# A list scheduler's table re-measured, and VectorE's two-tile steps placed outside GpSimd's

### What does this kernel compute?

```python
# layer 0: mean messages per edge label, then a gated update
agg = einsum('dbmn,bnh->bmdh', mask / (mask.sum(-1) + 1e-8), hid)
out = relu(agg @ Wd.T + bd)
r = sigmoid(out @ Wri.T + hid @ Wrh.T + ...);  z = sigmoid(...)
n = tanh(out @ Wni.T + r * (hid @ Wnh.T + bnh))
x = layernorm((1 - z) * n + z * hid) * gamma + beta
# layer 1, two rounds (1a, 1b); layer 2 alike, with values Wv and output Wo
scores = where(adj == 0, -1e10, (q @ k.T) / sqrt(128))
x = layer_norm(x + softmax(scores) @ x @ Wc.T)
# layer 3: eight heads of 32
h = softmax(where(adj == 0, -inf, q_h @ k_h.T / sqrt(32))) @ v_h
x = layer_norm(x + concat(h) @ Wo + bo)
```

### What was edited?

No instruction, tile or wait is added or removed. The table of durations in `parts_of` gets new numbers. A hand-over delay now depends on the pair of engines and is added where a step is consumed, by `delay`; before, 0.2 us were added to the end of a step for all its consumers, those on its own engine too. In `schedule`, a VectorE step of the kinds in `DVE_PORT` that would start while a GpSimd step of the kinds in `POOL_PORT` runs is now taken to start when that GpSimd step ends. A group that opens a set of PSUM banks for one batch element now keeps the other element's group steps out until the next group, but lets score and transpose tiles in between. The table of urgencies is unchanged.

```diff
-MM, MM_HALF, TURN = 0.217, 0.119, 0.48
+MM, MM_HALF, TURN = 0.232, 0.119, 0.4
+LAG = {("PE", "ACT"): 0.2, ("PE", "DVE"): 0.2, ("PE", "Pool"): 0.25, ("ACT", "PE"): 0.24, ("ACT", "DVE"): 0.14, ("ACT", "Pool"): 0.2,
+       ("DVE", "PE"): 0.23, ("DVE", "ACT"): 0.12, ("DVE", "Pool"): 0.35, ("Pool", "DVE"): 0.1, ("Pool", "PE"): 0.2, ("SP", "PE"): 0.2}
+POOL_PORT = {"affine", "z", "xT"}
+DVE_PORT = {"xt", "x", "more", "wd", "in", "z", "ht"}
...
-    def add(engine, step, us, *needs, lag=0.2):
+    def add(engine, step, us, *needs, lag=0.0):
...
-    add("SP", ("x", b), 2.4, used, lag=2.5)
-    add("SP", ("xT", b), 2.4, used, lag=2.5)
+    add("SP", ("x", b), 0.6, used, lag=4.2)
+    add("SP", ("xT", b), 0.6, used, lag=5.0)
...
-            add("PE", ("xt", layer, b, dt), TURN, ("ACT", ("norm", layer, b)))
+            add("PE", ("xt", layer, b, dt), 0.47, ("ACT", ("norm", layer, b)))
...
-            add("ACT", ("xt", layer, b, dt), 1.33, ("PE", ("xt", layer, b, dt)))
+            add("ACT", ("xt", layer, b, dt), 1.34, ("PE", ("xt", layer, b, dt)))
             add("DVE", ("xt", layer, b, dt), 0.6, ("ACT", ("xt", layer, b, dt)))
-        add("Pool", ("affine", layer, b), 4.6, ("PE", ("xt", layer, b, 1)))
+        add("Pool", ("affine", layer, b), 5.0, ("PE", ("xt", layer, b, 1)))
...
-                add("DVE", ("S",) + ts[n], 0.6, ("PE", ("S",) + ts[n]))
+                add("DVE", ("S",) + ts[n], 0.61, ("PE", ("S",) + ts[n]))
...
-            add("DVE", ("pv", layer, b, ip), 1.8, ("PE", ("pv", layer, b, ip)), ("Pool", ("affine", BEFORE[layer], b)))
-        add("DVE", ("norm", layer, b), 3.3, lag=0.0)
+            add("DVE", ("pv", layer, b, ip), 1.5 if ip else 1.95, ("PE", ("pv", layer, b, ip)), ("Pool", ("affine", BEFORE[layer], b)))
+        add("DVE", ("norm", layer, b), 3.28)
...
+def delay(producer, consumer, lag):
+
+    (pe, p), (ce, c) = producer, consumer
+    if (p[0], c[0]) == ("norm", "norm") and (pe, ce) == ("DVE", "ACT"):
+        return -0.79 if p[1] == "0" else -0.53
+    if (p[0], c[0]) == ("norm", "xt"):
+        return -0.55
+    return lag + (0.0 if pe == ce else LAG.get((pe, ce), 0.2))
...
-            after.setdefault(need, []).append((part[:2], parts[need][3]))
+            after.setdefault(need, []).append((part[:2], delay(need, part[:2], parts[need][3])))
...
-                if order[e] and groups and order[e][-1] == groups[-1] and opens(groups[-1]) not in (None, b):
+                if step[0] not in ("S", "T") and groups and opens(groups[-1]) not in (None, b):
                     continue
...
-            start = max([free[e]] + [end[p] for p in needs])
+            start = max([free[e]] + [end[p] + delay(p, (e, step), parts[p][3]) for p in needs])
+            if e == "DVE" and step[0] in DVE_PORT:
+                start = max([start] + [to for a, to in port[-8:] if a <= start < to])
...
-        end[e, step] = start + us + lag
+        end[e, step] = start + us
+        if e == "Pool" and step[0] in POOL_PORT:
+            port.append((start, start + us))
```

More of the change, by code:

```diff
@@ L86, in norm @@
     def norm(layer):
-        add("ACT", ("norm", layer, b), 0.95, ("DVE", ("norm", layer, b)))
+        add("ACT", ("norm", layer, b), 1.0, ("DVE", ("norm", layer, b)))
     o = b - SLOTS
     used = old("PE", ("ov", o, HEADS - 1, 1))
-    add("SP", ("x", b), 2.4, used, lag=2.5)
-    add("SP", ("xT", b), 2.4, used, lag=2.5)
-    add("Pool", ("lab", b), 1.2, old("PE", ("S", ("3", o, HEADS - 2), NT - 1)), lag=4.0)
-    add("Pool", ("adj", b), 1.2, old("DVE", ("S", ("3", o, HEADS - 1), NT - 1)), lag=4.0)
-    add("DVE", ("label", b), 1.8, ("Pool", ("lab", b)), used)
+    add("SP", ("x", b), 0.6, used, lag=4.2)
+    add("SP", ("xT", b), 0.6, used, lag=5.0)
+    add("Pool", ("lab", b), 0.9, old("PE", ("S", ("3", o, HEADS - 2), NT - 1)), lag=6.0)
+    add("Pool", ("adj", b), 0.9, old("DVE", ("S", ("3", o, HEADS - 1), NT - 1)), lag=6.0)
+    add("DVE", ("label", b), 1.75, ("Pool", ("lab", b)), used)
     add("PE", ("cnt", b), 4 * MM, ("DVE", ("label", b)))
@@ L100, in parts_of @@
     for n in range(NT):
[L101 to L106, removed]
+        add("DVE", ("rc", b, n), 0.81, ("ACT", ("cnt", b)))
+    add("DVE", ("high", b), 0.75, ("PE", ("high", b)))
+    add("ACT", ("x", b), 0.94, ("SP", ("x", b)))
+    add("DVE", ("x", b), 1.15, ("ACT", ("x", b)))
+    add("ACT", ("xT", b), 0.95, ("SP", ("xT", b)), ("PE", ("high", b)))
+    add("Pool", ("xT", b), 2.35, ("ACT", ("xT", b)))
     for ht in range(DT):
@@ L110, in parts_of @@
     for ht in range(DT):
[L111 to L114, removed]
+        add("DVE", ("agg", b, ht), 0.61, ("PE", ("agg", b, ht)), old("SP", ("store", o)))
+        add("ACT", ("agg", b, ht), 0.52, ("DVE", ("agg", b, ht)))
+    add("DVE", ("more", b), 1.22, ("ACT", ("agg", b, 1)))
+    add("DVE", ("bias", b), 0.6, ("Pool", ("adj", b)))
     add("PE", ("more", b), 0.0, ("DVE", ("more", b)))
     add("PE", ("wd", b, 0), 5 * MM, ("DVE", ("more", b)))
-    add("DVE", ("labels", b), 0.05, ("PE", ("wd", b, 0)), lag=0.0)
+    add("DVE", ("labels", b), 0.05, ("PE", ("wd", b, 0)))
     add("PE", ("wd", b, 1), 7 * MM, ("DVE", ("labels", b)))
     for et in range(DT):
-        add("ACT", ("wd", b, et), 1.1, ("PE", ("wd", b, 1)))
-        add("DVE", ("wd", b, et), 0.6, ("ACT", ("wd", b, et)))
+        add("ACT", ("wd", b, et), 1.15, ("PE", ("wd", b, 1)))
+        add("DVE", ("wd", b, et), 0.61, ("ACT", ("wd", b, et)))
     add("PE", ("hn", b, 0), 6 * MM, ("Pool", ("xT", b)))
@@ L124, in parts_of @@
     for et in range(DT):
-        add("ACT", ("hn", b, et), 0.5, ("PE", ("hn", b, et)))
+        add("ACT", ("hn", b, et), 0.57, ("PE", ("hn", b, et)))
     for et in range(DT):
@@ L129, in parts_of @@
         add("PE", ("z", b, et), 12 * MM)
[L130 to L135, removed]
+        add("ACT", ("r", b, et), 0.59, ("PE", ("r", b, et)))
+        add("DVE", ("in", b, et), 1.32, ("PE", ("in", b, et)), ("ACT", ("r", b, et)))
+        add("ACT", ("in", b, et), 0.65, ("DVE", ("in", b, et)))
+        add("Pool", ("z", b, et), 1.24, ("ACT", ("in", b, et)))
+        add("ACT", ("z", b, et), 0.58, ("PE", ("z", b, et)))
+        add("DVE", ("z", b, et), 1.34, ("Pool", ("z", b, et)), ("ACT", ("z", b, et)))
     for ip in range(2):
-        add("PE", ("lt", b, ip), TURN, ("DVE", ("z", b, 1)))
-    add("DVE", ("norm", "0", b), 5.1, ("PE", ("lt", b, 1)), lag=0.0)
+        add("PE", ("lt", b, ip), 0.47, ("DVE", ("z", b, 1)))
+    add("DVE", ("norm", "0", b), 4.99, ("PE", ("lt", b, 1)))
     norm("0")
@@ L142, in transposed @@
         for dt in range(DT):
-            add("PE", ("xt", layer, b, dt), TURN, ("ACT", ("norm", layer, b)))
+            add("PE", ("xt", layer, b, dt), 0.47, ("ACT", ("norm", layer, b)))
         for dt in range(DT):
-            add("ACT", ("xt", layer, b, dt), 1.33, ("PE", ("xt", layer, b, dt)))
+            add("ACT", ("xt", layer, b, dt), 1.34, ("PE", ("xt", layer, b, dt)))
             add("DVE", ("xt", layer, b, dt), 0.6, ("ACT", ("xt", layer, b, dt)))
-        add("Pool", ("affine", layer, b), 4.6, ("PE", ("xt", layer, b, 1)))
+        add("Pool", ("affine", layer, b), 5.0, ("PE", ("xt", layer, b, 1)))
     def split(*step):
-        add("ACT", step, 0.55, ("PE", step))
-        add("DVE", step, 0.63, ("ACT", step))
+        add("ACT", step, 0.58, ("PE", step))
+        add("DVE", step, 0.64, ("ACT", step))
     def tiles(units, us):
@@ L169, in tiles @@
             if n < len(ts):
-                add("ACT", ("S",) + ts[n], 0.71, ("DVE", ("S",) + ts[n]))
+                add("ACT", ("S",) + ts[n], 0.72, ("DVE", ("S",) + ts[n]))
             m = n - lag
@@ L174, in tiles @@
                 h = u[2]
-                add("PE", ("ov", b, h, half), 8 * MM_HALF, ("DVE", ("T", u, 2 * half + 1)),
+                add("PE", ("ov", b, h, half), 1.03, ("DVE", ("T", u, 2 * half + 1)),
                     ("PE", ("ht", b - 1, 3)) if b and h == 0 else None)
-                add("ACT", ("ov", b, h, half), 0.35, ("PE", ("ov", b, h, half)),
+                add("ACT", ("ov", b, h, half), 0.28, ("PE", ("ov", b, h, half)),
                     ("PE", ("ht", b, h // 2 - 1)) if h > 1 else ("PE", ("ht", b - 1, 3)) if b else None)
@@ L181, in tiles @@
                     add("PE", ("ht", b, p), TURN, ("ACT", ("ov", b, h, 1)), ("PE", ("hx", b - 1, 1)) if b and p == 0 else None)
-                    add("ACT", ("ht", b, p), 0.3, ("PE", ("ht", b, p)), ("DVE", ("ht", b, p - 1)) if p else
+                    add("ACT", ("ht", b, p), 0.28, ("PE", ("ht", b, p)), ("DVE", ("ht", b, p - 1)) if p else
                         ("DVE", ("ht", b - 1, 3)) if b else None)
-                    add("DVE", ("ht", b, p), 1.2, ("ACT", ("ht", b, p)),
+                    add("DVE", ("ht", b, p), 1.03, ("ACT", ("ht", b, p)),
                         ("PE", ("hx", b, 0)) if p == 2 else ("PE", ("hx", b - 1, 1)) if b and not p else None)
@@ L215, in parts_of @@
     for n, step in enumerate(order):
```

(20 more changed lines are left out.)

### What did one profiled run look like?

One profiled execution on the slowest core, in us unless ns is written; L12 is line 12 of the kernel. 1 busy time (PEld: TensorE's weight loads), 2 busy tenths in 40 slices (PEclk: granted clock), 3 DMA queues, 4 the chain that ended last, 5 costly groups with the idle time before them and its releaser, 6 DMA issues.

```text
span 2746.5 us, 42067 instructions
## 1 busy us (share of the span) xinstructions
PE 2283.7 (83%) x14104; PEld 1967.7 (72%) x14104; DVE 2199.4 (80%) x5386; ACT 1636.2 (60%) x3454; POOL 514.6 (19%) x248
## 2 busy tenths in 40 slices
PE   3888888887989878888888888888988889888886
PEld 2777776776768767777767777677876778767775
DVE  4687977779877898788886888867888778878786
ACT  3455764567744676447764577544875458745585
POOL 1221112211122121221121211222012220123101
PEclk7999999999999999999999999999999999999998
DMA  5001320013200132001310023200221002210011
GB/s 169 1 1 30 78 56 9 1 34 73 57 8 1 40 75 48 9 1 46 75 43 9 1 48 76 47 1 7 56 70 39 1 15 65 61 32 1 24 47 39
DMA packets 76094, 102.56 MB, mean 37 GB/s; under 512 B 13792, under 2 KB 46560, under 8 KB 75488
## 3 DMA queue, kind: packets, MB, share of 16 engines
q1 hardware_dynamic: 58976, 82.91, 10.6%
q0 software_dynamic: 16896, 16.78, 4.0%
HBM read 57.69 MB, written 8.39 MB: 24 GB/s over the span
## 4 chain that ended last, share of the span: by engine, by line
PE 55%; DVE 32%; ACT 5%; issue 5%; POOL 1%; DMA 1%; SPq 0%; POOLq 0%; DVEq 0%; ACTq 0%
PE group_bank L1189 34%; PE transposed_bank L1195 9%; PE scores_bank L1189 9%; DVE xT_low L1086 5%; DVE probs L1107 3%; DVE probsT_low L1114 3%; DVE ln_stats L943 2%; DVE x_nodes L949 2%; DVE one_over_count L1019 2%; DVE x_nodes L982 2%; PE group_bank L1254 1%; ACT probsT_high L905 1%; DVE ln_newton L975 1%; DVE nan_without_edge L1150 1%; DVE ln_var L968 1%
## 5 line engine op out<-in xcount | busy, mean ns | idle before, releaser
L897 ACT ACTIVATE probs<-probs,negated_row_max 128x512 f32<-128x512 f32 x704 | 509.4, 725 | 191.6 <-DVE negated_row_max L1107 185.8
L1107 DVE CUSTOM_DVE_ANT_0 probs<-scores_bank,mask_bias 128x512 f32<-128x512 f32 x704 | 467.4, 682 | 80.3 <-PE scores_bank L1189 54.8
L1114 DVE TENSOR_TENSOR probsT_low<-transposed_bank,probsT_high 128x512 fp32r<-128x512 f32 x704 | 466.3, 683 | 65.6 <-ACT probsT_high L905 64.3
L1195 PE MATMUL transposed_bank<-identity,probs 128*128 128x128 f32 x2816 | 412.3, 278 | 51.5 <-DVE probsT_low L1114 39.9
L905 ACT CAST probsT_high<-transposed_bank 128x512 fp32r<-128x512 f32 x704 | 394.7, 587 | 90.8 <-PE transposed_bank L1195 84.6
L828 POOL TENSOR_TENSOR x_nodes<-x_nodes,rows_replicated 128x1024 f32<-128x1024 f32 x80 | 197.3, 2466 | 1252.0 <-PE group_bank L1284 1032.8
L1195 PEld LDWEIGHTS transposed_bank<-identity,probs 128*128 128x128 f32 x2816 | 332.0, 143 | 118.5 <-issue 55.4
L1189 PE MATMUL group_bank<-xT_low,weights_high 128*128 128x512 f32 x512 | 216.3, 422 | 136.1 <-DVE xT_low L1086 134.8
L1189 PE MATMUL group_bank<-probsT_low,v 128*128 128x256 f32 x1024 | 282.4, 307 | 55.7 <-DVE take_more L1024 54.9
L1189 PE MATMUL group_bank<-probsT_high,v 128*128 128x256 f32 x1024 | 261.9, 288 | 0.0
L1189 PEld LDWEIGHTS group_bank<-probsT_low,v 128*128 128x128 f32 x1024 | 200.7, 196 | 60.7 <-DVE take_more L1024 58.4
(11 more groups left out here) (155 smaller groups left out, 5363.9 us busy)
## 6 DMA issues: line engine op xcount, KB each, us to landing
x_unsplit<-in_x SPq DMA_DIRECT2D x16, 512.0 KB, 3.7
x_features<-in_xT SPq DMA_DIRECT2D x16, 512.0 KB, 4.4
labels_T<-in_adjT POOLq DMA_DIRECT2D x16, 512.0 KB, 5.9
mask_bias<-in_adj POOLq DMA_DIRECT2D x16, 512.0 KB, 5.8
stack_q<-q_high SPq DMA_DIRECT2D x128, 64.0 KB, 2.0
stack_k<-q_high SPq DMA_DIRECT2D x128, 64.0 KB, 2.0
stack_q<-xT_high SPq DMA_DIRECT2D x128, 64.0 KB, 2.0
stack_k<-xT_high SPq DMA_DIRECT2D x128, 64.0 KB, 2.0
```

The costliest lines, as they stand in the source:

```text
L897: nc.scalar.activation(ring(k), ring(k), ACT.Exp, bias=nmax[:, shift_col(k)], scale=-1.0, accum_out=rsum[:, slot(u[1]), u[2], it:it + 1]). ...
L1107: nc.vector.tensor_tensor_reduce(out=ring(k), in0=psS[:, n % 2, :], in1=mbias[slot(b)][:, it, :], scale=1.0, scalar=HIGHEST, op0=ALU.add, ...
L1114: nc.vector.tensor_sub(ptl[slot(u[1])][:, :, o], turned(k).rearrange("p (j i) -> p j i", j=NT), f32(pth[slot(u[1])][:, :, o])).then_inc(pt ...
L1195: mm = nc.tensor.transpose(ps[:, n * P:(n + 1) * P], src, ident[:])
```

### How long did it take before?

| | before |
|---|---|
| time, median of 3 | 2753.37 us (2749.87 to 2756.58) |
| profiled execution: its time, its span | 2748.26 us, 2746.5 us |
| TensorE matmuls, busy share of the span | 83% |
| VectorE | 80% |
| ScalarE | 60% |
| GpSimd | 19% |
| chain that ended last, by engine | TensorE 55%, VectorE 32%, ScalarE 5%, issue 5% |
| granted TensorE clock, mean | 0.937 |

### Did it help?

Change in run time: +2.0%.

| | before | after |
|---|---|---|
| time, median | 2753.36 us | 2806.36 us |
| ratio to before, 95% interval | | 1.020 (1.0172 to 1.0228) |
| span of the profiled execution | 2746.5 us | 2803.0 us |
| TensorE busy / not busy | 2283.7 / 462.8 us | 2357.4 / 445.6 us |
| VectorE busy | 2199.4 us | 2036.5 us |

The kernel is 53 us slower.

The account below looks back on a forecast made before the run. TensorE was taken to bound the kernel, with gaps left by the in-order queues. A third of 134.8 us and a tenth of 81 us, some 53 us, gave 2753 - 53 = 2700 us, between 2635 and 2775.

Parts of the forecast that it names:

- The first lever: VectorE's two-tile step, held by GpSimd, placed behind GpSimd's steps: about a third of TensorE's 134.8 us low-part wait saved.
- the second lever: Corrected pitches and hand-overs in the table: about a tenth of TensorE's 81 us of score and transpose tile waits saved.
- The way in which it was said to end slower: Steps behind GpSimd's two operations too late for projections: 3.6 us per layer start, a sixth of 230 us uncovered, 2791 us.

### Why was the prediction wrong?

The prediction was 2700 us (2635 to 2775), faster; measured were 2806 us, 2.0% slower than before.

**The main cause.** The new numbers in the table make a worse order under the unchanged urgencies. With the durations and hand-over delays alone, without the rule for GpSimd's steps and with the old condition on opening groups, the kernel takes 2853.0 us, 99 us more than before. The rule for GpSimd's steps then gives back 65 us (2788.1 us with it), and the new condition on opening groups costs 18 us more (2806.4 us). That adds up to the 53 us. The parts depend on each other: without the rule the same condition costs 54 us (2853.0 to 2907.3 us). Neither the rule nor the condition was run with the old table.

**The first lever was right about the hold, not about the wait.** The prediction said that VectorE's split of the transposed activations was held up by GpSimd, 1.95 us at the median instead of 0.68 us, that this was behind TensorE's wait of 134.8 us for the low part, and that placing the split later saves a third of that wait, 45 us. The hold came out as said: in the changed kernel the step takes 0.68 us and VectorE is busy 163 us less. Taking the rule out made the changed kernel 101 us slower, and 65 us slower with the old condition on opening groups. But the wait hung on the order more than on the hold. With the new numbers alone and the step held at 2.21 us, it was already down to 62.7 us, in a kernel 99 us slower. The rule took it only to 55.7 us, while the wait of the transposes for normalised rows fell from 142.1 to 64.3 us. So the 45 us were not confirmed as worked out, although the rule gave more than that on top of the new table.

**The step that failed was the second lever.** The prediction took new pitches and hand-overs for a small gain, a tenth of 81 us of waits for score and transpose tiles, and took the rest of the order to stay as good as it was. Measured, these numbers alone cost 99 us. The 81 us did shrink a little (41.1 to 34.0 and 39.9 to 33.7 us), but with TensorE's waits at the same tiles for ScalarE, DMA and other VectorE steps they went from 117 to 124 us. And all five queues were reordered. With the new numbers alone the transposes wait 142.1 us for normalised rows, 26.2 us before; with the hand-over delays alone 122.3 us. With the durations alone that wait is 23.8 us, but the one for the low part rises from 134.8 to 160.1 us. In the changed kernel TensorE's idle time ahead of the transposes is 119.0 us, from 28.6 us. Of it, 51.2 us are for a PSUM bank that other steps waited 54.9 us for before. So TensorE waits 97 us less for the low part and is idle only 17 us less in all: most of the wait moved to other steps.

**In the trace the loss lies in TensorE's time at half clock.** TensorE is idle 17 us less than before and busy 74 us more. The clock records sum to 474.7 us at half clock (1.2 instead of 2.4 GHz), from 347.0 us, and 109 us more of TensorE's busy time lie there, which is worth some 47 to 55 us by estimate. The prediction had no term for the clock. How far the half clock is a cause is settled only in part. With 384 extra matmuls, 94 us of work, put into the waits at the transposes, the time at half clock fell to 383.4 us and the kernel took 2796.0 us, 10 us less, with intervals that overlap. The waits took up 74 us of the added work, and the shorter time at half clock pays for the rest. That does not show that the clock is all of the loss.

**The way in which it was said to end slower was not the one.** The prediction put 2791 us on split steps that come too late behind GpSimd. The time is near that by luck: without the rule that places them there the kernel takes 2907.3 us, not less.

**Why numbers read from the trace give a worse order** is not settled. It is not one half of the table: the durations alone cost 66 us and the hand-over delays alone 94 us. The negative delays after the layer norm, which let the transposes count as startable early, are a part: without them the changed kernel takes 2784.5 us, 22 us less. The order before rests on its urgencies: without them it takes 2953.2 us, 199 us more. That these were fitted to the old numbers and lose worth under the new ones is argued from this, not shown; the new table without urgencies was not run, nor the new table with others.

### What carries over to other kernels?

Better numbers in a greedy scheduler do not have to give a better order. Putting durations and delays read from the trace into the table, with the hand-set tie-breaks left alone, cost 99 us here, almost twice the net loss, and hid a rule worth 65 us on top of it. Time each part of such a change by itself; of the three, only the rule gained. Before a wait is put down to the step that it waits for, see whether it only moves: the wait for the low part fell from 134.8 to 62.7 us with that step as slow as ever, and the kernel got slower. When waits on the busiest engine move and don't shrink, look at its granted clock: here TensorE's idle time went down by 17 us and the kernel took 53 us more.

### What did the runs show of the hardware?

A VectorE step with both inputs in SBUF is held only to the end of GpSimd's current instruction, not of its pair. The rows ahead of the prediction leave out the GpSimd instruction that held the first of the two steps:

```profile
1086.72 2.38 POOL L813 TENSOR_TENSOR xT_low<-x_features,xT_high 128x1024 fp32r<-128x1024 f32 x1 [13.74 <-ACT xT_high L844]
```

The first step began at 1088.29 us and ended 1.37 us later, 0.55 us after this instruction ended at 1089.11. The second, 2.84 us long, ended 0.55 us after GpSimd's multiply, although the add followed at once. On the line of these steps 89 took over 0.8 us before the change and 22 after, and each ended 0.545 to 0.554 us after the end of a GpSimd instruction. The rule places the step behind the whole pair, which the new table has as 5.0 us; a rule that lets it in between the two was not run. The Trainium skill, page "SBUF — State Buffer", section "SBUF: two separate sides", says that of a VectorE step with two SBUF inputs and a GpSimd operation that reads SBUF, the one that starts first has the shared ports for its whole instruction and the other waits; the trace agrees.

A small VectorE step is held in the same way: a product of two 128x4 tiles took 162 ns at its shortest and 1707 ns at the median before, and 163 ns at the median after. In the round shown above it began at 1092.54 before, while GpSimd's add ran, and ended 2.15 us later, 0.02 us after the add; after, it began at 1104.26, ahead of GpSimd's at 1105.11, and took 0.16 us. Tile view, before and after, min/median/max ns:

```profile
L1150 DVE TENSOR_TENSOR nan_without_edge<-nan_without_edge,row_has_edge x16: 162/1707/2159, 333.5 to 2726.3; 128x4 f32<-128x4 f32 x16
```

```profile
L1169 DVE TENSOR_TENSOR nan_without_edge<-nan_without_edge,row_has_edge x16: 161/163/1146, 329.2 to 2783.7; 128x4 f32<-128x4 f32 x16
```
